# Attention scores: queries and keys in two float32r parts instead of three bfloat16 parts

## What was changed

Queries and keys are split into a float32r rounding and its float32 remainder. Three products of parts and two rows for the maximum give 50 rows a head, and two heads lie in partitions 0 to 49 and 64 to 113 of one buffer. A step computes two heads against 512 queries instead of one head against 1024, and successive matmuls for maxima alternate between the halves. The stationary and moving operands of these matmuls are float32r. GpSimd subtracts once and ScalarE casts once per chunk where each did so twice; the stores to DRAM are 64 instead of 96, each of twice the bytes; VectorE waits for earlier stores before it writes `full`. The rows of ones are loaded by DMA instead of being set by GpSimd, and the maxima are split in two VectorE operations instead of four. TensorE's loop over the first three pairs of experts is unrolled.

```diff
@@ -49,11 +35,16 @@
 HALVES = 2 * G4 * KT
 QT = S // P
 VW = HD + 1
-ARENA = 18688
-TERMS = 6
+ARENA = 2 * 9344
+TERMS = 3
 PAIR = HD // 2
 KROWS = TERMS * HD
-AUG = KROWS + 3
+AUG = KROWS + 2
+HALF = P // 2
 BISECT = 26
 LO, HI = 32, 16
...
@@ -222,7 +214,8 @@
         base = view(2 * TPC * D).rearrange("p (c t d) -> p c t d", c=2, t=TPC)
         at[0] = after_xnT
         full = view(2 * 2 * 2 * CH).rearrange("p (c o e t) -> p c o e t", c=2, o=2, e=2)
-        parts = view(2 * 2 * 3 * CH, BF16).rearrange("p (c o r e t) -> p c o r e t", c=2, o=2, r=3, e=2)
+        high = view(2 * 2 * 2 * CH).rearrange("p (c o e t) -> p c o e t", c=2, o=2, e=2)
+        halves_of = [high, full]
         latents = Vg[:, :, :, :, :].rearrange("p a k h d -> p (a k h d)")
         ctq, ctkv = latents[:, 0:CH], latents[:, CH:2 * CH]
...
@@ -261,8 +254,7 @@
         hmax = marks[:, 0:2 * MAXES].rearrange("p (c n) -> p c n", c=2)
         nmax = marks[:, 2 * MAXES:2 * MAXES + G4 * QT]
         rsum = view(2 * 16).rearrange("p (c t h) -> p c t h", c=2, t=4)
-        nrest = view(P)[0:G4 * QT, :]
-        nparts = view(3 * P // 2, BF16)[0:G4 * QT, :].rearrange("p (r q) -> p r q", r=3)
+        nparts = view(2 * P)[0:G4 * QT, :].rearrange("p (r q) -> p r q", r=2)
         assert at[0] <= ARENA - 2 * 4096, at[0]
         at[0] = 0
         accb = view(QT * D).rearrange("p (t d) -> p t d", t=QT)
...
@@ -271,9 +263,13 @@
         OT = view(KB * S).rearrange("p (k t) -> p k t", k=KB)
         pvs = view(S)
-        qkb = [qkbuf[:, n, :, :, :] for n in range(2)]
-        qkb += [arena[:, ARENA - (2 - n) * 4096:ARENA - (1 - n) * 4096].bitcast(BF16).rearrange("p (o h s) -> p o h s", o=2, h=G4)
-                for n in range(2)]
+        qk_at = [front_at, front_at + 16384, arena_at + 4 * ARENA - 32768, arena_at + 4 * ARENA - 16384]
+        qkb = [nc.alloc_sbuf_tensor_at(f"qk{n}", [P, 2, 2, S], F32R, offset=qk_at[n]) for n in range(NG)]
+        def half_rows(w, n):
+            return slice(w * HALF, w * HALF + n)
         PS = ctx.enter_context(nc.psum_tensor("PS", [P, 8, 512], F32))
...
@@ -297,6 +293,10 @@
         def score_bank(g, st, half):
             return SCORES[(g * HALVES + st * 2 + half) % 3]
+        def max_at(n):
+            return n % 2 * (4 * QT) + n // (4 * QT) * (2 * QT) + n // 2 % (2 * QT)
         lead_uses = [("max", 0, 2), ("max", 1, 2), ("neg",)] + [("max", n, 2) for n in range(2, AHEAD)]
         LEAD = MAXES + len(lead_uses)
...
@@ -394,34 +394,41 @@
             def store_parts(b, cc):
                 sp.wait_ge(s["parts_done"], (b * 2 + cc) * 2 + 6)
                 for o in range(2):
-                    for r in range(3):
+                    for r in range(2):
                         for eo in range(2):
-                            dst = qk[o, bass.ds(b, 1), eo, :, r, :, cc * CH:(cc + 1) * CH].rearrange("b h j t -> (b h) j t")
-                            sp.dma_start(dst, parts[:, cc, o, r, eo, :]).then_inc(s[f"qk_out{cc}"], 16)
+                            dst = qk[o, bass.ds(b, 1), eo, :, :, r, :, cc * CH:(cc + 1) * CH].rearrange("b h w j t -> (b h w) j t")
+                            sp.dma_start(dst, halves_of[r][:, cc, o, eo, :]).then_inc(s[f"qk_out{cc}"], 16)
             with sp.Fori(0, NCH // 2 - 1) as b:
                 for cc in range(2):
                     store_parts(b, cc)
-                    sp.wait_ge(s[f"qk_out{cc}"], b * 192 + 192)
+                    sp.wait_ge(s[f"qk_out{cc}"], b * 128 + 128)
                     sp.sem_inc(s["parts_free"], 1)
             def load_qk(b, g):
                 sem_in = s[f"qk_in{g}"]
-                for eo in range(2):
-                    row = eo * KROWS // 2
-                    for n0, n in ((0, 3), (3, 2), (5, 1)):
-                        src = qk[0, bass.ds(b, 1), eo, g * G4:(g + 1) * G4, 0:n, :, :].rearrange("b h r j t -> (b r j) h t")
-                        lo = row + n0 * PAIR
-                        sp.dma_start(qkb[g][lo:lo + n * PAIR, 0, :, :], src).then_inc(sem_in, 16)
-                    for n, part in enumerate((0, 0, 0, 1, 1, 2)):
-                        src = qk[1, bass.ds(b, 1), eo, g * G4:(g + 1) * G4, part, :, :].rearrange("b h j t -> (b j) h t")
-                        lo = row + n * PAIR
-                        sp.dma_start(qkb[g][lo:lo + PAIR, 1, :, :], src).then_inc(sem_in, 16)
+                for w in range(2):
+                    for eo in range(2):
+                        row = w * HALF + eo * KROWS // 2
+                        for o, n0, n in ((0, 0, 1), (0, 1, 2), (1, 0, 2), (1, 2, 1)):
+                            src = qk[o, bass.ds(b, 1), eo, g * 2:(g + 1) * 2, w, 0:n, :, :].rearrange("b h r j t -> (b r j) h t")
+                            lo = row + n0 * PAIR
+                            sp.dma_start(qkb[g][lo:lo + n * PAIR, o, :, :].bitcast(F32), src).then_inc(sem_in, 16)
+            def load_ones(g):
+                for w in range(2):
+                    for part in range(2):
+                        lo = w * HALF + KROWS + part
+                        sp.dma_start(qkb[g][lo:lo + 1, 1, :, :].rearrange("p h (a t) -> p (h a) t", t=RUN).bitcast(F32),
+                                     ones[0:2 * S // RUN, :]).then_inc(s["ones_in"], 16)
             sp.wait_ge(s["added"], 2 * (NCH - 1))
             load_qk(0, 0)
+            sp.wait_ge(s["ones_done"], 1)
+            load_ones(0)
             sp.wait_ge(s["tok_ready"], 1)
             load_expert(0, 0)
             load_biases(0, 0)
...
@@ -446,9 +454,11 @@
             def load_aug(g, count):
                 sp.wait_ge(s["side_done"], count)
-                for part in range(3):
-                    sp.dma_start(qkb[g][KROWS + part:KROWS + part + 1, 0, :, :].rearrange("p h (t q) -> p (h t) q", q=P),
-                                 nparts[:, part, :]).then_inc(s["aug_in"], 16)
+                for w in range(2):
+                    for part in range(2):
+                        lo = w * HALF + KROWS + part
+                        sp.dma_start(qkb[g][lo:lo + 1, 0, :, :].rearrange("p h (t q) -> p (h t) q", q=P).bitcast(F32),
+                                     nparts[w * 2 * QT:(w + 1) * 2 * QT, part, :]).then_inc(s["aug_in"], 16)
             load_aug(0, MAXES + 3)
...
@@ -539,11 +549,7 @@
             def split_rest(c, cc):
                 for o in range(2):
                     pool.wait_ge(s["cast1"], c * 2 + o + 1)
-                    nc.gpsimd.tensor_tensor(out=full[:, cc, o, :, :], in0=full[:, cc, o, :, :], in1=parts[:, cc, o, 0, :, :],
-                                            op=ALU.subtract).then_inc(s["resid"], 1)
-                for o in range(2):
-                    pool.wait_ge(s["cast2"], c * 2 + o + 1)
-                    nc.gpsimd.tensor_tensor(out=parts[:, cc, o, 2, :, :], in0=full[:, cc, o, :, :], in1=parts[:, cc, o, 1, :, :],
+                    nc.gpsimd.tensor_tensor(out=full[:, cc, o, :, :], in0=full[:, cc, o, :, :], in1=high[:, cc, o, :, :],
                                             op=ALU.subtract).then_inc(s["parts_done"], 1)
             with pool.Fori(0, PROBED // 2) as b:
...
@@ -597,14 +603,6 @@
                     pool.wait_ge(s["v_done"], NCH + 1)
                     for g in range(2):
                         copy_values(0, g)
-                if e == 2:
-                    for c in range(2):
-                        pool.wait_ge(s[f"qk_out{c}"], 192 * (NCH // 2))
-                if 2 <= e < 2 + NG:
-                    pool.wait_ge(s["wsel_done"], e + 1)
-                    nc.gpsimd.memset(qkb[e - 2][KROWS:AUG, 1, :, :], 1.0).then_inc(s["ones_rows_done"], 1)
-                    pool.wait_ge(s["ones_rows_done"], e - 1)
                 pool.wait_ge(s["o_done"], e + 2)
                 if e >= 1:
                     pool.wait_ge(s[f"o_out{1 - cc}"], 64 * ((e - 1) // 2 + 1))
...
@@ -680,10 +678,7 @@
                 act.wait_ge(s["parts_free"], c + 1)
                 for o in range(2):
                     act.wait_ge(s["added"], c * 2 + o + 1)
-                    nc.scalar.activation(parts[:, cc, o, 0, :, :], full[:, cc, o, :, :], ACT.Copy).then_inc(s["cast1"], 1)
-                for o in range(2):
-                    act.wait_ge(s["resid"], c * 2 + o + 1)
-                    nc.scalar.activation(parts[:, cc, o, 1, :, :], full[:, cc, o, :, :], ACT.Copy).then_inc(s["cast2"], 1)
+                    nc.scalar.activation(high[:, cc, o, :, :].bitcast(F32R), full[:, cc, o, :, :], ACT.Copy).then_inc(s["cast1"], 1)
             copy_latents(0)
...
@@ -738,9 +733,10 @@
                         kt, j = divmod(st, G4)
                         if not (first and g == 0 and kt < 2):
                             act.wait_ge(s["pv_ready"], n * KT + kt - 1)
-                        for half in range(2):
-                            act.wait_ge(s["sc_ready"], n * HALVES + st * 2 + half + 1)
```

(76 more changed lines are left out.)

## The program it belongs to

```python
xn = layernorm(x)
ct_q, ct_kv = xn @ Wd_q + b, xn @ Wd_kv + b
query = heads(ct_q @ Wu_q + b) + heads(rope(ct_q @ Wq_r + b))     # 16 heads of 16
key   = heads(ct_kv @ Wu_k + b) + heads(rope(xn @ Wk_r + b))
value = heads(ct_kv @ Wu_v + b)
attn  = softmax(query @ key.T / sqrt(272))                        # 1024 x 1024 a head
out   = (attn @ value) @ Wo + b
...   # experts: top 512 of 4096 tokens each, layer norm, fc1, gelu, fc2, weighted scatter-add
return x + out + experts(xn)
```

## Baseline

| | |
|---|---|
| time, median of 3 runs | 1367.75 us (1367.59 to 1369.28) |
| profiled execution, span | 1365.0 us |
| busy: PE / PEld / DVE / ACT / POOL | 1266.5 / 526.7 / 978.1 / 692.0 / 284.5 us |
| chain that ended last | PE 73%, DVE 10%, issue 7%, POOL 5% |
| score matmuls (99 rows, 512 columns) | 1024 |
| matmuls for the maxima (96 rows, 512 columns) | 960 |

### Its profile

One profiled execution on the slowest core, in us unless ns is written; L12 is line 12 of the kernel. 1 busy time (PEld: TensorE's weight loads), 2 busy tenths in 40 slices (PEclk: granted clock), 3 DMA queues, 4 the chain that ended last, 5 costly groups with the idle time before them and its releaser, 6 DMA issues.

```text
span 1365.0 us, 23706 instructions
## 1 busy us (share of the span) xinstructions
PE 1266.5 (93%) x8022; PEld 526.7 (39%) x8022; DVE 978.1 (72%) x1778; ACT 692.0 (51%) x1221; POOL 284.5 (21%) x211
## 2 busy tenths in 40 slices
PE   4776876899999999999999999999999999999998
PEld 2333433566566665233233242332342332343324
DVE  8699998332222227888988979887879889878822
ACT  3513131131111113777676657676656776666795
POOL 6546465553444421000000100000100000100010
PEclk8999888799999998999999999998999999999999
DMA  8621314366553311022024022113020221300010
GB/s 279 195 50 46 92 46 88 118 198 166 151 143 96 97 28 17 2 47 48 5 45 74 14 41 56 26 48 67 16 48 12 68 49 19 61 2 2 32 33 32
DMA packets 78068, 90.57 MB, mean 66 GB/s; under 512 B 14344, under 2 KB 62472, under 8 KB 77832
## 3 DMA queue, kind: packets, MB, share of 16 engines
q1 hardware_dynamic: 71816, 80.63, 23.3%
q0 software_dynamic: 6144, 8.52, 3.2%
HBM read 59.11 MB, written 29.49 MB: 65 GB/s over the span
## 4 chain that ended last, share of the span: by engine, by line
PE 73%; DVE 10%; issue 7%; POOL 5%; DMA 2%; ACT 1%; DVEq 0%; SPq 0%; POOLq 0%; ACTq 0%
PE PS L1305 20%; PE PS L1212 19%; PE PS L1330 16%; PE PS L1278 8%; POOL acc L613 3%; PE PS L1229 2%; PE PS L1261 2%; DVE cand L822 2%; DVE qkbuf L863 1%; DVE qkbuf L860 1%; DMA arena<-table,idx 1%; PE PS L1220 1%; POOL arena L573 1%; PE PS L1189 1%; DVE stat L772 1%
## 5 line engine op out<-in xcount | busy, mean ns | idle before, releaser
L743 ACT ACTIVATE expP<-PS 128x512 f32<-128x512 f32 x1024 | 555.4, 595 | 264.3 <-PE PS L1330 264.0
L972 DVE TENSOR_REDUCE marks<-PS 128x1 f32<-128x512 f32 x960 | 627.0, 688 | 76.2 <-PE PS L1212 74.9
L1305 PE MATMUL PS<-expP,Vg 128*17 128x256 f32 x4096 | 321.3, 386 | 0.1
L1212 PE MATMUL PS<-arena 96*128 96x512 bf16 x512 | 190.7, 384 | 0.0
L1212 PE MATMUL PS<-qkbuf 96*128 96x512 bf16 x448 | 170.6, 390 | 4.4 <-issue 2.7
L1330 PE MATMUL PS<-qkbuf 99*128 99x512 bf16 x512 | 155.5, 385 | 0.0
L1330 PE MATMUL PS<-arena 99*128 99x512 bf16 x512 | 153.4, 380 | 0.0
L1305 PEld LDWEIGHTS PS<-expP,Vg 128*17 128x17 f32 x4096 | 68.2, 95 | 210.5 <-issue 204.0
L711 ACT ACTIVATE arena<-PS,arena 128x512 f32<-128x512 f32 x64 | 43.9, 687 | 194.4 <-PE PS L1261 194.4
L1278 PE MATMUL PS<-expP,arena 128*128 128x256 f32 x512 | 121.0, 395 | 0.0
L1261 PE MATMUL PS<-arena,expP 128*128 128x512 f32 x256 | 119.2, 592 | 1.9 <-DVE arena L1006 1.7
(11 more groups left out here) (134 smaller groups left out, 1073.7 us busy)
## 6 DMA issues: line engine op xcount, KB each, us to landing
expP<-fc SPq DMA_DIRECT2D x16, 1024.0 KB, 7.9
qk<-arena SPq DMA_DIRECT2D x96, 128.0 KB, 2.3
qkbuf<-qk SPq DMA_DIRECT2D x112, 64.0 KB
arena<-qk SPq DMA_DIRECT2D x112, 64.0 KB
qkbuf<-x SPq DMA_DIRECT2D x8, 512.0 KB, 4.4
acc<-arena SPq DMA_DIRECT2D x8, 512.0 KB, 3.9
table<-arena SPq DMA_DIRECT2D x8, 512.0 KB, 4.1
arena<-acc SPq DMA_DIRECT2D x4, 1024.0 KB, 11.8
```

The source lines that it names most:

```text
L743: nc.scalar.activation(expP[:, kt % 2, j, half * 512:(half + 1) * 512], PS[:, score_bank(g, st, half), :], ACT.Exp, scale=SCALE).then_inc( ...
L972: nc.vector.tensor_reduce(hmax[:, which, u[1]:u[1] + 1], PS[:, bank, :], AX.X, ALU.max).then_inc(s["side_done"], 1)
L1212: ins = mm(PS[:, bank, :], q[:, j, qt * P:(qt + 1) * P], k[:, j, half * 512:(half + 1) * 512], start=True, stop=True)
L1305: ins = mm(PS[LO * j:LO * j + VW, 4 + half, q0:q0 + 256], Vg[:, g % 2, kt, j, :], expP[:, kt % 2, j, quarter * 256:(quarter + 1) * 256], s ...
```

## A guess before measuring

TensorE was taken to bound attention, with VectorE taking over at 1.38 us a step. Gains of 58, about 8 and perhaps 4 us summed to 70 us, hence about 1300 us; predicted 1302 us, range 1265 to 1395 us.

## Timing with the edit

The edit saved 5.8% of the run time.

| | before | after |
|---|---|---|
| time, median | 1367.67 us (1366.47 to 1369.28, 4 runs) | 1286.61 us (1284.06 to 1291.82, 4 runs) |
| ratio | | 0.9416 (95% interval 0.939 to 0.9443) |
| span of the profiled execution | 1365.0 us | 1286.6 us |

A forecast was written before the change was run, and what follows sets the result against it.

The forecast's parts named there:

- two halves of TensorE's array at work together: In attention, neighbouring matmuls in different halves overlap, so four cost about 0.45 us instead of 0.88 us.
- float32r streams like bfloat16: Condition for attention's gain: a float32r matmul streams at the bfloat16 rate; a rate far below would be worse than 1450 us.
- TensorE's step would fall to 1.1 us: In attention, TensorE's step of 1.53 us falls to about 1.1 us if the halves overlap.
- VectorE would take over at 1.38 us a step: In attention, VectorE's unchanged reductions become the limit at about 1.38 us; 58 us go between 600 and 1200 us.
- the experts would not change: The experts' stage stays full of float32 matmuls; its change in time was counted as zero.
- The way to the other side: Float32r weights load at twice the time or halves do not overlap: step grows 0.2 us, about 1450 us; slower 0.25.

## Review

### Why the prediction was right, and which of its terms were off

The prediction was 1302 us for a measured 1286.6 us (before: 1367.7 us), by the mechanism it named, two halves of TensorE's array at work together.

**Main cause.** A step of attention has two matmuls for maxima and two for scores of 512 columns each. With two heads in the two halves of the array, two of them stream at once. Where the halves alternate, the four take 0.66 to 0.68 us instead of 0.97 us and the step 1.22 us instead of 1.53 us; on average over the steps with two maxima it is 1.33 us, and attention takes 771 us instead of 850 us. With the same float32r data, but each matmul over both heads' rows (full array), the step was 1.70 us and the kernel took 1443.8 us, 157 us more than the changed one and 77.5 us more than before; with every matmul in one half the step was 1.69 us at the full clock. So the overlap is worth up to 0.47 us a step, about 0.35 us on average, and the type by itself costs 0.17 us of it back. The measured 80 us are the difference of a gain of 157 us and a price of 77.5 us, nearly all of it in attention.

**That float32r streams like bfloat16: right, with a rest.** In the full array two scores of 512 columns took 0.47 us, where two of bfloat16 take 0.44 us. The weight load is 0.18 us instead of 0.10 us.

**That TensorE's step would fall to 1.1 us: too low, by two terms put at nothing.** The sum is right for bfloat16: with two bfloat16 parts in the halves, a step in which TensorE did not wait for VectorE took 1.10 us. The first missing term is the type. With float32r the best steps take 1.22 us, and the second pair starts 0.34 us behind the first instead of 0.23 us. The longer weight load fits this difference; that it is the load was not tried by itself. The second missing term is the order. In about half the steps (209 of 430) the first maximum and the first score lie in the same half, and those take 1.24 and 1.45 us in turn. With the two scores exchanged, it was the other steps that took 1.23 and 1.47 us, and the kernel as a whole the same 1286.7 us. The mean is 1.33 us.

**A price for each change between divided and whole array, which the forecast did not have: none in attention, 0.3 to 0.4 us among the experts.** The Trainium skill says, on the page "TensorEngine Tiling (Array Packing)", section "Key Properties", that different tiles can run their loads and matmuls in parallel and that a change of the tiling mode drains TensorE. The runs agree with the first: with bfloat16 two pairs started 0.23 us apart, where single matmuls start 0.22 us apart. As to the second, with bfloat16 in the halves a step of attention took 0.10 us beyond its streaming where it took 0.09 us before, so no new price shows there; a lone half-array matmul among the experts' full-array ones lengthened the step by 0.29 us (1.94 to 2.23 us). The drain would explain this; the trace does not show it by itself.

**That VectorE would take over at 1.38 us a step: wrong.** The two reductions of a pair span 1.34 us, but back to back sixteen took 9.66 us, 0.60 us each, so VectorE's floor is about 1.21 us. In the changed kernel TensorE stays the limit, with its mean of 1.33 us: with the reductions cut to a quarter of their columns the kernel gained 18 us, and the mean step only fell to 1.31 us. The forecast time, made from 1.38 us, came out 15 us high. That it came so close is in part luck: TensorE's real mean happens to lie near the floor that the forecast gave to VectorE.

**That the experts would not change: right as a sum, wrong as a reason.** A lone half-array matmul among full-array float32 ones lengthens their step from 1.94 to 2.34 us, 26 us in all. Some 18 us of it were hidden: before, TensorE waited about 2 us an expert for gathered rows (12.2 us in all) and its granted clock averaged 0.97 between 300 and 500 us; after, the waits are gone and the clock is 1.00. The stretch of these matmuls took 243.8 us before and 245.3 us after, so something else took up the other few; what, is open. With float32r over the full array the step was 1.95 us, the waits were back (11.6 us) and the clock was at 0.97 again. That it is the wait that brings the clock down is likely and was not tried.

**The way to the other side, about 1450 us if the halves did not overlap or the weights loaded more slowly.** It was real: it is nearly the time of float32r without overlap, 1443.8 us.

**What is open.** Why steps whose first two matmuls share a half are long only every other time. And what a kernel gains in which all steps alternate: 209 steps at 1.30 instead of 1.37 us would give about 15 us, an estimate from the two means, not tried.

### What to carry to other kernels

Matmuls with about 50 rows, placed so that both halves of the array have work in the same stretch, streamed in half the time that they took one after another. It matters that neighbours in program order lie in different halves (1.22 us a step against 1.24 and 1.45 us in turn), so when two streams are interleaved, count which half each step really begins with. Do not scatter single half-array matmuls among whole-array ones (0.3 to 0.4 us for a lone one here). Before a surplus is put down to the layout, look at the loads: a step can be held by the reduction that frees its bank, as the 1.20 us with bfloat16 were. For the floor of the engine that comes next, take the distance of starts in a long back-to-back run and not the span of one or two instructions. And take the mean over many steps, not one step: 1.24 us would have promised a gain of 125 us in attention, where 79 us came.

### What the runs showed of the hardware beyond expectation

- A stream with all these matmuls in one half got a granted clock of 0.50 from 550 to 950 us, with TensorE busy 350 of the 350 us from 550 to 900 us, in both profiled executions; all five timed ones took 1648.7 to 1651.3 us. The same number of matmuls over 96 to 98 rows kept 1.00 there, and the kernel took 1443.8 us. Ahead of the fall TensorE was busy too (48.55 us of the 50 us from 500 us). After 1000 us the same stream of half-array matmuls had 0.97. What lifts it was not tried.
- Shorter dips of the same kind stand in the changed kernel: of the stretch from 545 to 560 us all was at 0.50, and a step took 2.13 us there instead of 1.22 us. This is the window of it:

```profile
545.00:560.00 15.00, 15.00 (x88) 4.64 (x92) 9.13 (x15) 7.43 (x15) 2.58 (x2) 0.50 0.21 26
```

- With float32r, four matmuls of 512 columns in the order lower, upper, lower, upper took 0.66 to 0.68 us up to the next kind of matmul; in the order upper, upper, lower, lower they took 0.89 and 0.68 us in turn (from 650.60 and 652.05 us in the changed kernel). At a granted clock of 0.50 the two orders took the same: 2.13 and 2.14 us a step.
- A float32r matmul's weight load of 50 x 128 took 0.18 us, as long as the 0.19 us of a float32 load of 128 x 128, and nearly twice the 0.10 us of bfloat16 over 99 x 128.
